# Order of a queue's transfers in a convolution, and where the shared expert's last rows are waited for

### Which function is being tuned?

```python
x = x + tanh(g_xattn[0]) * L0_xattn(ctx, ctx, layernorm(x), ssm_kernel, D)   # convolution stage
x = x + tanh(g_ffn[0]) * L0_ffn(layernorm(x), ...)                           # shared expert + 2 of 8 routed experts
x = x + tanh(g_xattn[1]) * L1_xattn(...)
x = x + tanh(g_ffn[1]) * L1_ffn(...)

# L0_xattn: per head of 8 channels, all pairs k_i * v_j along the length ...
kv = einsum('bhil,bhjl->bijhl', k_, v_)
y = irfft(rfft(kv, 2 * L) * rfft(ssm_kernel, 2 * L))[..., :L]    # a causal convolution along the length
out = einsum('bijhl,bhil->bjhl', y + kv * D, q_)

# L0_ffn
moe_out = sum over experts e of combine[:, e] * (silu(x @ gate[e]) * (x @ up[e])) @ down[e]   # top 2 of 8
shared = silu(x @ s_gate + s_gate_b) * (x @ s_up + s_up_b) @ s_down + s_down_b
```

### Which lines change?

In the convolution the sync engine issues the next Toeplitz load between a step's stores and its residual loads; before, it came behind the residual loads, ahead of the next step's stores. In the shared phase the wait for its stores is moved to the end of the routed experts' phase; for this the buffer `x1_in` and the semaphore `x1s_stored` now live through both phases. VectorE's comparison `behind` is moved from the end of `slots()` to the start of `places()`, so behind the last block's gating product.

```diff
             for s in range(STEPS):
-                if s + T_BUFS < STEPS:
-                    load_toeplitz(s + T_BUFS)
+                if s == 0:
+                    load_toeplitz(T_BUFS)
                 store(s)
+                if s + T_BUFS + 1 < STEPS:
+                    load_toeplitz(s + T_BUFS + 1)
                 if s + 2 < STEPS:
                     load_res(s + 2)
...
-        x_in = [x_first, sb("x1_in", [P, 4, D])[:, :, :]]
+        x_in = [x_first, w.x1_in[:, :, :]]
...
-        down_done, bias_added, out_done, out_stored = sem("down_done"), sem("bias_added"), sem("out_done"), sem("out_stored")
+        down_done, bias_added, out_done, out_stored = sem("down_done"), sem("bias_added"), sem("out_done"), w.x1s_stored
...
                 sp.dma_start(x1s_d[:, c * 4:c * 4 + 4, :], x_in[u]).then_inc(out_stored, 16)
-            sp.wait_ge(out_stored, NCH * 16)
             sp.wait_ge(xn_stored, NCH * 16)
...
                 then(*(V.tensor_reduce(slot_f[:, n, :], placed[n][:, :, :], AX.X, ALU.add) for n in range(2)))
+                then(V.tensor_copy(k.slots[:, :, :], slot_f[:, :, :]))
+
+            def places():
+
                 slot = slot_f[:, :, :].rearrange("p n t -> p (n t)")
-                then(V.tensor_copy(k.slots[:, :, :], slot_f[:, :, :]),
-                     V.tensor_tensor(behind[:, :, :], slot.unsqueeze(2).to_broadcast([P, C, TILES + 1]),
+                then(V.tensor_tensor(behind[:, :, :], slot.unsqueeze(2).to_broadcast([P, C, TILES + 1]),
                                      edges[:, :].unsqueeze(1).to_broadcast([P, C, TILES + 1]), ALU.is_ge))
-
-            def places():
-
-                slot = slot_f[:, :, :].rearrange("p n t -> p (n t)")
                 then(V.tensor_reduce(behind_count[:, :], behind[:, :, :], AX.X, ALU.add),
...
             sp.wait_ge(MU["stored"], NJ * KD * 16)
+            sp.wait_ge(w.x1s_stored, NCH * 16)
             for u in range(U):
...
-                w.down_loaded = nc.alloc_semaphore("w_down_loaded")
+                w.x1_in = sb("x1_in", [P, 4, D])
+                w.down_loaded, w.x1s_stored = nc.alloc_semaphore("w_down_loaded"), nc.alloc_semaphore("x1s_stored")
```

More of the change, by code:

```diff
@@ L866, in slots @@
                 then(*(V.tensor_reduce(slot_f[:, n, :], placed[n][:, :, :], AX.X, ALU.add) for n in range(2)))
-                slot = slot_f[:, :, :].rearrange("p n t -> p (n t)")
-                then(V.tensor_copy(k.slots[:, :, :], slot_f[:, :, :]),
-                     V.tensor_tensor(behind[:, :, :], slot.unsqueeze(2).to_broadcast([P, C, TILES + 1]),
-                                     edges[:, :].unsqueeze(1).to_broadcast([P, C, TILES + 1]), ALU.is_ge))
+                then(V.tensor_copy(k.slots[:, :, :], slot_f[:, :, :]))
             def places():
                 slot = slot_f[:, :, :].rearrange("p n t -> p (n t)")
+                then(V.tensor_tensor(behind[:, :, :], slot.unsqueeze(2).to_broadcast([P, C, TILES + 1]),
+                                     edges[:, :].unsqueeze(1).to_broadcast([P, C, TILES + 1]), ALU.is_ge))
                 then(V.tensor_reduce(behind_count[:, :], behind[:, :, :], AX.X, ALU.add),
```

### What does the profiler show before the change?

The page is one execution under the profiler, slowest core; times in us unless marked ns, Lnnn a source line. Parts: engine busy times, 40 slices in busy tenths (PEclk is TensorE's granted clock), DMA queues, the critical chain, the costliest instruction groups (busy, mean ns, idle before and its releaser), DMA issues. The chain is left out here.

```text
span 1856.2 us, 27893 instructions
## 1 busy us (share of the span) xinstructions
PE 1593.5 (86%) x9596; PEld 931.4 (50%) x9596; DVE 1107.5 (60%) x2218; ACT 736.5 (40%) x1390; POOL 510.2 (27%) x428
## 2 busy tenths in 40 slices
PE   2878884899969999948888886579999999999997
PEld 1767673344426666624444443245555555555554
DVE  4977864534562322246857666566757667676663
ACT  2331211433311332224433332274656656565562
POOL 2446560433322444224424233102011020101000
PEclk7899987999989999969989998789999999999998
DMA  9323433433457576454344222850514325041341
GB/s 194 107 81 123 137 132 117 148 120 110 139 172 184 140 172 172 108 215 154 91 131 118 87 88 83 335 110 12 118 38 87 74 50 125 17 108 43 71 78 48
DMA packets 274301, 215.21 MB, mean 116 GB/s; under 512 B 184770, under 2 KB 223170, under 8 KB 272530
## 3 DMA queue, kind: packets, MB, share of 16 engines
q1 hardware_dynamic: 240288, 159.87, 32.2%
q0 software_dynamic: 9264, 30.15, 5.5%
q10 hardware_dynamic: 24642, 23.76, 4.3%
HBM read 120.33 MB, written 49.63 MB: 92 GB/s over the span
## 5 line engine op out<-in xcount | busy, mean ns | idle before, releaser
L2019 POOL TENSOR_TENSOR s_h_lo<-s_h,s_h_hi 128x512 f16<-128x512 f32 x32 | 37.0, 1155 | 553.0 <-DVE s_h_hi L2230 553.0
L511 PE MATMUL ring<-prod_hi,toep 128*128 128x288 f16 x320 | 95.7, 299 | 34.9 <-DVE terms L431 19.5
L1207 DVE TENSOR_TENSOR e_h<-e_up,e_silu 128x352 f32<-128x352 f32 x39 | 20.5, 525 | 153.8 <-ACT e_silu L1166 143.1
L304 POOL TENSOR_TENSOR prod_lo<-prod,prod_hi 128x2304 f16<-128x2304 f32 x16 | 73.2, 4575 | 134.4 <-ACT prod_hi L346 134.4
L2248 PE MATMUL s_ring<-w_mu,s_xt_hi 128*128 128x512 f16 x256 | 99.0, 387 | 3.6 <-DVE s_xt_lo L2151 3.1
L2250 PE MATMUL s_ring<-w_mu,s_xt_lo 128*128 128x512 f16 x256 | 98.5, 385 | 0.0
L2249 PE MATMUL s_ring<-w_mu,s_xt_hi 128*128 128x512 f16 x256 | 98.4, 385 | 0.0
L2248 PE MATMUL s_acc<-w_w,s_g_hi 128*128 128x512 f16 x256 | 97.1, 379 | 0.2
L2248 PE MATMUL s_ring<-w_w,s_xt_hi 128*128 128x512 f16 x256 | 97.0, 379 | 0.0
L2249 PE MATMUL s_ring<-w_w,s_xt_hi 128*128 128x512 f16 x256 | 97.0, 379 | 0.0
L2250 PE MATMUL s_ring<-w_w,s_xt_lo 128*128 128x512 f16 x256 | 97.0, 379 | 0.0
(11 more groups left out here) (377 smaller groups left out, 4763.7 us busy)
## 6 DMA issues: line engine op xcount, KB each, us to landing
expert_rows<-e_y SPq DMA_DIRECT2D x39, 256.0 KB
a_part_in<-in_L_ffn_W ACTq DMA_DIRECT2D x32, 256.0 KB
w_split<-a_part_q ACTq DMA_DIRECT2D x32, 256.0 KB, 2.5
w_w<-w_split SPq DMA_DIRECT2D x8, 1024.0 KB, 15.0
toep<-ssm_split SPq DMA_DIRECT2D x14, 512.0 KB, 7.4
stage<-in_L_ffn_gate_w SPq DMA_DIRECT2D x8, 704.0 KB
stage<-in_L_ffn_up_w SPq DMA_DIRECT2D x8, 704.0 KB
c_rows<-in_ctx SPq DMA_DIRECT2D x8, 512.0 KB, 11.3
```

The source lines that it names most:

```text
L304: nc.gpsimd.tensor_tensor(prod_lo[:, u].rearrange("p k e r -> p (k e r)"), prod[:, u, :], prod_hi[:, u].rearrange("p k e r -> p (k e r)"), ...
L511: nc.tensor.matmul(out, w_hi, hi, start=(n == 0), stop=False)
```

### How long did it take before?

| what | before |
| --- | --- |
| time, median of 3 | 1850.38 us (1847.68 to 1852.98) |
| the profiled execution: own time, span | 1857.93 us, 1856.2 us |
| PE busy over the span | 1593.5 us (86%) |
| DVE busy over the span | 1107.5 us (60%) |
| PE and DVE busy from 70 to 270 us (convolution) | 166.38 us and 156.74 us of 200 |
| granted TensorE clock in that stretch | 0.92 |
| Toeplitz load, issue to landing | 5.7 / 8.0 / 19.1 us (least, median, most) |
| store of a chunk of shared rows, issue to landing | 4.1 / 4.5 / 9.8 us |

### Faster or slower?

The kernel needs nearly the same time, 0.4% less.

| | before | after |
| --- | --- | --- |
| time, median of 20 runs each | 1850.73 us | 1843.37 us |
| ratio of the times, 95% interval | | 0.996 (0.9952 to 0.9969) |
| the profiled execution: own time, span | 1857.93 us, 1856.2 us | 1842.06 us, 1840.3 us |
| start of the first Toeplitz product of step 8 | 175.65 us | 165.24 us |
| the same of step 15, the last one | 276.53 us | 263.34 us |

The change made the kernel 0.4% faster, 7.4 us by the medians. The two profiled executions differ by 16 us: the one of before, 1857.93 us, lies above the longest of its 20 timed runs, 1854.31 us. So sizes are taken from the timed runs, and mechanisms from the traces.

A forecast was written before the change was run, and what follows sets the result against it. The prediction took TensorE as the convolution's busiest engine (166 of 200 us), idling mostly on one wait per step for the Toeplitz load. 20 us there plus 4 us at the shared phase's end made 24 us: 1827 us, from 1816 to 1842 us.

The forecast's parts named there:

- The end of the shared phase: Between shared and routed experts' phases: the last store's landing of about 4.5 us leaves the path, counted as 4 us.
- The 1.48 us comparison of VectorE: At the end of the shared phase: moving it within VectorE's unbroken tail is worth nothing.
- Where TensorE idles in the convolution: Ahead of each step's first Toeplitz product: 15.4 us under "issue" and about 6.7 us under VectorE are waits for the load.
- That the load lands about 8 us after its issue, wherever it is issued: Convolution's Toeplitz load: lands about 8 us after issue, so issuing it 5.2 us earlier removes nearly all 22 us of waits.
- The term put at 20 us: In the convolution: issuing the Toeplitz load 5.2 us earlier removes nearly all of 22 us of TensorE waits; 20 us kept.
- The rival that the prediction named: In the convolution: a late Toeplitz load delays residual rows and VectorE's addition in most steps; about 1857 us, chance 0.02 (slower).
- the delay of the residual rows: In the convolution: residual rows are issued 0.5 us later but needed more than a step later, so no cost was counted.

### Why was the prediction wrong?

The forecast was 1827 us, from 1816 to 1842 us: 20 us from issuing the Toeplitz load earlier in the convolution and 4 us from the end of the shared phase. The kernel took 1843.37 us, 7.4 us less than before.

**The main cause: two of the sixteen transfer engines were full, before and after, and the order of a queue that feeds full engines is worth little.** Each step moves sixteen transfers of 16 rows of 2 KB, and they all ride on the same two engines: from 150 to 250 us the mean busy share of the sixteen never fell under 0.130 before and 0.129 after in any us, which is two engines' 0.125 with a little over. The Toeplitz load uses all sixteen; fourteen are done after about 4 us, and the last two land behind the row packets. Cutting the same eight transfers each way along the batch, so that they ride on eight engines, with number, size and order unchanged, brought the changed kernel from 1843.37 to 1815.24 us; steps then came 11.3 us apart to the end. With the rows on two engines they come 13.9 us apart from step 8 on, and in the kernel before, with the old order, 14.1 us. The Trainium skill, page "DMA: Bandwidth & Descriptors", section "Why a DMA increments its semaphore by 16 and not by 1", has the rule that fits this: the slowest dimension on both sides decides the number of engines, and it was 2 in memory before the cut and 8 after it; the trace agrees, with two landing signals per row transfer before the cut and eight after it.

**The end of the shared phase: right.** The prediction took the last store's landing off the path, 4 us. With only the shared phase changed (the wait and VectorE's comparison moved) the kernel took 1845.41 us against 1850.06 us (ratio 0.997, 0.9954 to 0.9986), and the step from the last store's issue to the next phase fell from 5.37 to 1.52 us. The four stores of before landed 4.1 to 4.8 us after their issue; the longest landing given there, 9.8 us, is of a later load from the same buffer. The 1.48 us comparison of VectorE was forecast to be worth nothing; the last store is issued 240.7 to 241.0 us after the phase began in the three traces with the comparison moved, and 241.4 to 243.5 us after it in the three without. The moved wait stands behind that store and cannot reach it, so the comparison may be worth 0.4 us or more; no run had it alone, and this stays open.

**Where TensorE idles in the convolution: right.** The prediction read 15.4 us of "issue" waits and 6.7 us of those booked to VectorE as waits for the Toeplitz load. In the trace of before, every step from step 5 on (the steps are counted from 0) starts 0.09 us after the load's landing, and these are the idle times ahead of them.

**That the load lands about 8 us after its issue, wherever it is issued: the step that failed.** I took the landing time of the old place for a constant of the load, and from it that issuing 5.2 us earlier takes nearly all of the 22 us of waits away. It was in good part a wait in a queue: issued earlier, the load takes 9.5 to 12.9 us to land from step 8 on (11.4 us on average) where it took 5.7 to 10.1 us (8.0 us), since row packets are still ahead of it on two engines. The waits fell from 22.1 to 16.4 us only. The term put at 20 us measured 4.1 us (1.9 to 6.1 us) with the Toeplitz load moved and nothing else changed. What the move does bring is in the steps ahead of step 8: VectorE's normalising makes the early steps slow (steps 2 and 3 take 18.5 and 20.9 us), the two engines catch up there, and steps 6 and 7 each start 11.4 and 11.3 us after the one ahead. Then the backlog is back, and the sync queue's residual loads take 6.5 to 9.2 us to issue where they took 5.2 us.

Part of this lead goes at the stage's end. The trace with only the shared phase changed has the convolution of before, and its execution lies at the median of its runs (1845.22 against 1845.41 us) where that of before was a long one; so it is the one to compare with. The changed kernel starts the last step 10.0 us ahead of it (13.2 us ahead of the trace of before), ends its last Toeplitz product 8.3 us ahead and starts the shared phase 3.8 us ahead (7.0 us). TensorE's granted clock was 0.86 in that last step, where it was 1.00. Behind it VectorE's last addition waited for residual rows, 2.9 us of the loss, and the last stores landed 5.0 us after the last issue, where it was 3.4 us.

**The rival that the prediction named, that late residual rows would hold up VectorE's addition in most steps: it came in one step of sixteen, the last.** The changed kernel's trace, to be read with the row's landing:

```profile
281.61 0.75 DVE L442 SCALAR_TENSOR_TENSOR gated<-rows_total,tanh_gates,res 128x512 f32<-128x512 f32 x1 [4.17 <-issue]
```

The last of the residual rows landed at 281.53 us and the addition began at 281.61 us; the wait of 4.17 us was for them. With the Toeplitz load moved and nothing else changed, the profile names the load itself, for 5.42 us. So the delay of the residual rows, which the prediction put at nothing since they are needed more than a step later, was not nothing in the last step.

The sign that was there to be read: the load's landing took 5.7 to 10.1 us in the later steps of the kernel before, which is no constant. The load issued at 169.90 us, on which the prediction's sum was made with 8 us, took 5.7 us; with 8 us it would have landed about 2 us behind the start of the product that needs it, at 175.65 us. The mean share of 0.35 over sixteen engines was far from full and hid two that never paused from 150 to 250 us.

### What carries over to other kernels?

Before moving a transfer earlier in a queue, see why it lands when it does: the spread of its landing time, the lowest busy share of the transfer engines in quiet stretches, and whether a few of its landing signals come much later than the rest. Here a floor of 2/16 that was never left went with two full engines, and the number of engines that a transfer is cut over was worth more than its place: the cut brought 24 us without the new order, the order 4 us without the cut.

### What did the runs show of the hardware that was not expected?

- A mean DMA share of 0.39 (before) and 0.40 (after) from 150 to 250 us went with two engines that did not pause for one us of the 100; with the rows on eight engines in the changed kernel the share is 0.51, and 5 slices of 1 us lie under 0.15 where 40 did.
- Issuing the same transfers can take longer: eight residual loads took 5.2 us to issue in the kernel before, 6.5 to 9.2 us in the changed one from 155 us on, and again 5.1 us there once the rows rode on eight engines. The two engines were full in the kernel before as well; why the issue is held up only with the new order was not tested.
- The packet of a 2 KB row took 87 ns on two engines and 103 ns on eight, on average; spreading made the single packet no faster.
